# The tail of an attention and expert layer on eight cores: other banks, another order of steps, and the last deviation on two other engines

## The chip, the cores and the metric

The kernel runs on the 8 cores of one Trainium2 chip. Four sequences are split over the cores, two cores to a sequence, and no core talks to another. The metric is the device time in microseconds of the slowest core. A core has five engines with a queue each: TensorE (PE; its weight loads are shown as PEld), VectorE (DVE), ScalarE (ACT), GpSimd (POOL) and SyncE (SP), which issues DMAs. They are ordered by semaphores that the program writes out.

## The reference

For x of 4 x 1024 x 128, float32, one block of attention with 16 heads of 64 and one layer of 16 experts with top-2 routing and a shared expert, each followed by a layer norm:

```python
q, k, v = (einsum('bse,hde->bhsd', x, W) + b for W, b in ((Wq, bq), (Wk, bk), (Wv, bv)))
scores = where(causal, -inf, einsum('bhsd,bhtd->bhst', q, k) / 8)
z = einsum('bhst,bhtd->bhsd', softmax(scores) / 8, v).reshape(b, s, h * dh) @ proj   # bhsd taken as rows
x = layernorm(x + z)
topk_w, topk_idx = top_k(softmax(x @ gate_w.T), 2)       # combine: 16 weights a token, 14 of them zero
routed = einsum('tei,eih,te->th', silu(x @ w_gate) * (x @ w_up), w_down, combine)
shared = (silu(x @ ws_gate) * (x @ ws_up)) @ ws_down
out = layernorm(x + routed + shared)
```

The reshape takes (b, h, s, d) as it lies, so a core that holds 8 heads of a sequence also holds all it needs for 512 rows of output. Layer norm is (x - mean) / sqrt(var + 1e-5).

## The kernel before

A core handles 8 heads as 4 pairs (`NPAIR`), each over 8 query tiles of 128 rows (`QT`). The main loop has 64 turns (`TURNS`), one for each pair, query tile and head, and 4 more in which late steps drain. In turn t TensorE transposes the probabilities of turn t - 4 (`transposes`, into the two banks of ps_t), computes the scores of turn t into ps_s, runs a part of the weighted values of a group of two query tiles (`weighted_values`, into ps_z), and then the steps that share the bank ps_m, in the order of the list `M_USES`: projections of the next pair, the output projection (`out`), the transpose of a normed row block (`xT`), gate logits (`logits`), transposed gate weights (`wT`) and early gate and up products (`gu`). Each of these waits in `shared` until every earlier user of ps_m has been read out (`m_freed`).

ScalarE takes the exponentials and copies half of each transposed tile. VectorE takes maxima, reciprocals and the other half. GpSimd divides the probabilities by their sums and splits the expert weights. On VectorE a turn's order is: copy, maximum, reciprocal, and then what the ps_m uses of the turn before have left, such as `rows_lo`, which reads the transposed row block from ps_m.

The expert layer works on two chunks of 256 tokens (c = 0, 1) and 9 tiles of 128 hidden units (k = 0 the shared expert, k = 1 to 8 pairs of experts). For each: `gate_up` (12 products on TensorE into a bank of ps_s), `silu` (ScalarE), `gated` (VectorE: silu times up), `expert_weights` (TensorE spreads the gate weights of a pair of experts over a bank), `weighted` (VectorE multiplies them in), `down` (TensorE, 2 token tiles into ps_t). Four gate_ups of chunk 0 run early, within the last pair's turns. Chunk 0 holds row blocks 0 and 1, chunk 1 blocks 2 and 3; a block of 128 rows comes from one pair of heads. Block 3 needs the last weighted values, their exchange through `zt` and `zs` by DMA (`take_z`, `move_z`), the output projection, the first norm (`first_moments`, `deviation`, `first_norm`) and the transpose.

At the end each block goes through `add_rows`, `last_moments`, `deviation` (GpSimd adds epsilon and raises to -0.5), `last_norm` (VectorE) and a store. The gates (`gate_logits`, `gate_exp`, `gates`) take maximum, exponential, sum, division, the top eight, their indices, comparison with a count, and products, in 10 numbered parts that VectorE places between other steps.

Lines that rows name: L474 three products (gate_up among them), L606 weighted values, L618 output projection, L632 logits, L690 expert weights, L707 down, L960 `rows_lo`, L993 top eight, L1024 the last gate step, L1034 `gated`, L1041 `weighted`, L1047 `add_rows`, L1058 `last_norm`, L902 the table load for silu ahead of chunk 1.

## Time and profile before

| | |
|---|---|
| median of 3 runs | 182.02 us (181.26 to 182.43) |
| the profiled execution | 181.71 us |
| its longest span (core 0) | 180.1 us; spans of the cores 178.0 to 180.1 us |
| busy share of the span, core 0 | TensorE 90%, VectorE 67%, ScalarE 58%, GpSimd 46% |
| HBM | 24 GB/s over the span |

The span is the time from a core's first to its last instruction; the time of the execution is 1.61 us longer than the longest span. The page is that of the slowest core; a matmul's end in it is modelled, so waits and distances between starts say more than busy shares. A row of a timeline merges neighbours of one kind: start, time from the first start to the last end, engine, line, operation, what it writes and reads, count, and in brackets how long the engine was idle before and what ended that.

### The profile page before, as it was taken

The page shows a single profiled execution, that of the slowest core. Times are in us where ns is not written, and L with a number is a line of the kernel's source. Part 1 is how long each engine was busy: PE and PEld are TensorE (multiplying, and loading weights), DVE is VectorE, ACT ScalarE, POOL GpSimd, SP SyncE. Part 2 cuts the span into 40 slices and gives each one's busy share as a digit, 9 for nine tenths or more (in the row PEclk, how much of TensorE's full clock was granted, in tenths as well). Part 3 has the DMA queues.
Part 4 walks back from the last instruction along what each step waited for, and adds up shares of the span by engine and source line. Part 5 has one row for each costly group of instructions (what it writes and reads, how often), then busy time and mean ns, then how long its engine had stood idle before and what let it go on. Part 6 is the DMA issues. An engine that isn't in the chain of part 4 may idle for free.

```text
span 180.1 us, 5382 instructions; the slowest of 8 cores (178.0 to 180.1 us)
## 1 busy us (share of the span) xinstructions
PE 162.0 (90%) x1668; PEld 118.9 (66%) x1668; DVE 121.2 (67%) x316; ACT 104.6 (58%) x250; POOL 82.6 (46%) x126
## 2 busy tenths in 40 slices
PE   5679998999999899999989999999999996898790
PEld 2346576667567766765776666678677785797690
DVE  1488978886747688574778858576884615448853
ACT  3543488785758478665846866585698805026200
POOL 7499334443725345422443578979677000100303
PEclk9999999999999999999999999999999998799998
DMA  5849983203608000370720018040000004000000
GB/s 106 232 95 233 275 303 85 71 0 78 159 13 206 21 4 0 63 177 0 172 69 0 4 36 197 5 118 5 0 4 0 4 14 102 2 0 4 18 15 29
DMA packets 15323, 13.13 MB, mean 73 GB/s; under 512 B 9280, under 2 KB 11200, under 8 KB 15296
## 3 DMA queue, kind: packets, MB, share of 16 engines
q1 hardware_dynamic: 13952, 12.27, 27.4%
q10 hardware_dynamic: 1344, 0.53, 1.1%
q8 instruction: 14, 0.23, 0.5%
q14 instruction: 13, 0.11, 0.2%
HBM read 4.14 MB, written 0.26 MB: 24 GB/s over the span
## 4 chain that ended last, share of the span: by engine, by line
PE 76%; issue 6%; DVE 5%; ACT 4%; DMA 3%; POOL 2%; ACTq 1%; SPq 1%; POOLq 0%; DVEq 0%
PE ps_z L606 20%; PE ps_t L586 12%; PE ps_s L554 10%; PE ps_m L474 9%; PE ps_s L532 6%; PE ps_m L618 5%; PE ps_s L474 4%; PE ps_t L707 3%; DMA raw<-w_v 3%; ACT probs L806 2%; PE ps_s L517 2%; PE ps_z L474 1%; DVE negmax L932 1%; DVE qk L916 1%; POOL split L393 1%
## 5 line engine op out<-in xcount | busy, mean ns | idle before, releaser
L354 POOL TENSOR_SCALAR probs<-probs,rinv 128x128 f32<-128x128 f32 (+7 forms) x64 | 47.6, 747 | 53.4 <-DVE rinv L938 53.4
L932 DVE TENSOR_REDUCE negmax<-ps_s 128x1 f32<-128x128 f32 (+7 forms) x64 | 48.2, 753 | 13.0 <-PE ps_s L517 12.8
L806 ACT ACTIVATE probs<-ps_s,negmax 128x128 f32<-128x128 f32 (+7 forms) x64 | 47.7, 745 | 6.0 <-DVE negmax L932 5.1
L606 PE MATMUL ps_z<-pt,v 128*64 128x256 f32 (+1 forms) x320 | 38.4, 368 | 0.5 <-DVE pt L783 0.4
L781 ACT COPY pt<-ps_t 128x384 f32<-128x384 f32 (+5 forms) x48 | 23.0, 479 | 24.7 <-PE ps_t L586 24.5
L783 DVE COPY pt<-ps_t 128x384 f32<-128x384 f32 (+5 forms) x48 | 26.5, 553 | 13.9 <-PE ps_t L586 13.9
L586 PEld LDWEIGHTS ps_t<-ident,probs 64*128 64x128 f32 x576 | 23.6, 139 | 9.4 <-issue 8.1
L586 PE MATMUL ps_t<-ident,probs 64*128 64x64 f32 x576 | 28.9, 229 | 0.1
L554 PE MATMUL ps_s<-kq 64*128 64x320 f32 (+3 forms) x96 | 26.0, 376 | 1.9 <-ACT probs L806 1.8
L606 PEld LDWEIGHTS ps_z<-pt,v 128*64 128x64 f32 x320 | 20.9, 136 | 10.1 <-issue 1.8
L554 PE MATMUL ps_s<-qk 64*128 64x320 f32 (+3 forms) x96 | 26.2, 379 | 0.4 <-ACT probs L806 0.2
L441 POOL TENSOR_TENSOR veps<-mv,epst 128x1 f32<-128x1 f32 x8 | 1.5, 190 | 34.6 <-DVE mv L950 17.5
L554 PEld LDWEIGHTS ps_s<-kq 64*128 64x128 f32 x96 | 15.1, 186 | 3.0 <-issue 2.7
L554 PEld LDWEIGHTS ps_s<-qk 64*128 64x128 f32 x96 | 15.1, 186 | 2.7 <-issue 2.5
L474 PE MATMUL ps_m<-split 128*128 128x512 f32 x48 | 15.3, 427 | 0.9 <-POOL split L395 0.6
L532 PE MATMUL ps_s<-qk 64*128 64x128 f32 (+3 forms) x96 | 13.5, 346 | 0.8 <-DVE qk L916 0.6
L517 PE MATMUL ps_s<-hide 64*128 64x128 bf16 (+1 forms) x128 | 13.4, 208 | 0.0
L938 DVE RECIPROCAL rinv<-rowsum 128x1 f32<-128x1 f32 x64 | 10.0, 156 | 4.4 <-ACT probs L806 3.7
L474 PE MATMUL ps_s<-xn,split 128*128 128x256 f32 x84 | 12.1, 290 | 0.8 <-DVE probs L1034 0.8
L806 ACT ACTIVATION_READ_ACCUMULATOR probs<-ps_s,negmax 128x1 f32 x64 | 12.8, 200 | 0.0
L532 PEld LDWEIGHTS ps_s<-qk 64*128 64x128 f32 x96 | 8.8, 186 | 5.1 <-issue 4.7
L474 PEld LDWEIGHTS ps_s<-xn,split 128*128 128x128 f32 x84 | 10.6, 188 | 1.7 <-issue 1.5
(133 smaller groups left out, 209.3 us busy)
## 6 DMA issues: line engine op xcount, KB each, us to landing
kq<-qk SPq DMA_DIRECT2D x8, 512.0 KB, 6.2
kq<-qk SPq DMA_DIRECT2D x8, 256.0 KB, 3.6
raw<-w_gate_up SPq DMA_DIRECT2D x2, 512.0 KB, 7.3
zs<-zt SPq DMA_DIRECT2D x8, 128.0 KB, 2.4
zs<-pt SPq DMA_DIRECT2D x6, 128.0 KB, 2.4
pw<-proj SPq DMA_DIRECT2D x1, 512.0 KB, 7.7
wd<-w_down SPq DMA_DIRECT2D x1, 512.0 KB, 6.3
raw<-w_qk SPq DMA_DIRECT2D x1, 384.0 KB, 6.6
```

Source lines behind the costliest of these rows:

```text
L354: nc.gpsimd.tensor_scalar(row, row, rinv[:, h, g % RING:g % RING + 1], SCALE, ALU.mult, ALU.mult).then_inc(probs_done, 1)
L474: last = nc.tensor.matmul(bank, a[x], b[y], start=i == 0, stop=i == 2 and not open_end)
L517: last = nc.tensor.matmul(tile[:, first:P], hide[rows, version, 0, :], hide[rows, version, 1, first:P], start=False, stop=version == 1)
L532: nc.tensor.matmul(score_tile(g, h), x[rows[h], 0, qt * P:(qt + 1) * P], y[rows[h], 1, 0:w], start=i == 0, stop=False)
L554: nc.tensor.matmul(score_tile(g, h)[:, keys[s]], source[s][rows[s], x, 0, qt * P:(qt + 1) * P], source[s][rows[s], y, 1, keys[s]], start=i ...
L586: last = nc.tensor.transpose(ps_t[:, half, at:at + DH], probs[rows, head, g % RING, kt * P:(kt + 1) * P], ident[rows, rows])
L606: last = nc.tensor.matmul(ps_z[h * DH:(h + 1) * DH, i0 * P:2 * P], v[:, kt, cols], pt[:, h, gm % 2, kt, i0:2, :].rearrange("p i q -> p (i ...
L781: nc.scalar.copy(dst, src).then_inc(evac_act, 1)
L783: nc.vector.tensor_copy(dst, src).then_inc(evac_dve, 1)
L806: nc.scalar.activation(probs[:, h, g % RING, 0:w], score_tile(g, h), ACT.Exp, bias=negmax[:, h, g % RING:g % RING + 1], accum_out=rowsum[: ...
L932: nc.vector.tensor_reduce(negmax[:, h, g % RING:g % RING + 1], score_tile(g, h), AX.X, ALU.max, negate=True).then_inc(max_done, 1)
L938: nc.vector.reciprocal(rinv[:, h, g % RING:g % RING + 1], rowsum[:, h, g % RING:g % RING + 1]).then_inc(rinv_done, 1)
```

## The change

Seven edits, all in the tail:

- The transposed gate weights of chunk 0 (`wT`) move from turn 66 to turn 64.
- The last transposes (head 1 of the last query tile) go into two half banks of ps_s in place of ps_t, without the wait for the copies of those before.
- The weighted values of the last group are split by query tile (`last_values`): seven key tiles for the first and eight for the second, 128 columns each, in place of 256 columns for seven key tiles and 128 for the eighth.
- gate_up 5 and 6 move from turns 66 and 67 to behind these weighted values; `down`, `expert_weights` and gate_up of chunk 0 are interleaved anew, and the expert weights of chunk 0 get banks by a list of their own. VectorE's order of `gated` and `weighted` follows.
- In chunk 1 the expert weights of two tiles are spread into one whole bank, and VectorE multiplies two tiles by one instruction (`weighted_two`).
- The gates take the top eight from the logits in place of the divided exponentials; indices, comparison and count no longer wait for the exponential, and only two values a token are divided. There are 9 parts in place of 10.
- The norms of blocks 0 and 1 go to GpSimd. The deviations of blocks 2 and 3 are a square root with epsilon as bias on ScalarE, behind a table load, and a reciprocal on VectorE.

```diff
-WEIGHTS_TURN = TURNS + 2
+WEIGHTS_TURN = TURNS
...
-FFN_TURNS = [TURNS, TURNS + 2, TURNS + 3]
+FFN_TURNS = [TURNS]
 GATED_AT = {TURNS + 3: [0, 1]}
-SILUS_AT = {TURNS + 2: [0, 1], TURNS + 3: [2, 3]}
-LATE_GATES = [range(0, 5), range(5, 7), range(7, 8), range(8, 10), (), ()]
+SILUS_AT = {TURNS + 3: [0, 1, 2, 3]}
+LATE_GATES = [range(0, 5), range(5, 7), range(7, 9), (), (), ()]
...
+        def t_bank(u, half):
+            if u == len(T_USES) - 1:
+                return [ps_s[:, 1, 0:BANK], ps_s[:, 0, BANK:S]][half]
+            return ps_t[:, half, :]
+        def weight_bank(k):
+            right, low, first = ps_s[:, 1, BANK:BANK + CHUNK], ps_z[:, 0:CHUNK], ps_m[:, 0:CHUNK]
+            return [right, first, right, low][k - 1] if k < 5 else [low, right][k % 2]
+        def pair_bank(p):
+            return [ps_m, ps_z][p % 2][:, :]
...
-                for t in range(NPAIR):
+                for t in range(TT):
                     deviation(1, t, t + 1, var2_done, t + 1, veps2_done, rstd2_done)
+                    at_least_apart(pool, rstd2_done, t + 1, passed_pool)
+                    nc.gpsimd.tensor_scalar(ob[:, t, :], res[:, t, :], mv[:, 1, t, 0:1], rstd[:, 1, t, 0:1],
+                                            ALU.subtract, ALU.mult).then_inc(ob_early, 1)
...
+                    if u < len(T_USES) - 1:
+                        at_least(pe, evac_act, u)
+                        at_least(pe, evac_dve, u)
...
+                def last_values(i):
+                    n, m = NPAIR - 1, MT - 1
+                    copied = T_OF[STEPS - 2 + i, 1] + 1
+                    pe.wait_ge(evac_act, copied)
+                    pe.wait_ge(evac_dve, copied)
+                    if i == 0:
+                        pe.wait_ge(z_done, GROUPS - 1)
+                    for kt in range(2 * m + 1 + i):
+                        for h in range(2):
+                            cols = slice(n * P + h * DH, n * P + (h + 1) * DH)
+                            last = nc.tensor.matmul(ps_z[h * DH:(h + 1) * DH, i * P:(i + 1) * P], v[:, kt, cols],
+                                                    pt[:, h, (GROUPS - 1) % 2, kt, i, :], start=kt == 0,
+                                                    stop=kt == 2 * m + i)
+                    if i == 1:
+                        last.then_inc(pv_done, 1)
...
+                def weights_of_two(p):
+                    if p == 1:
+                        pe.wait_ge(m_freed, M_OF["wT", 1] + 1)
+                    pe.wait_ge(hid_done, ROUTED + max(p - 2, 0))
+                    for i in range(2):
+                        last = nc.tensor.matmul(pair_bank(p)[:, i * CHUNK:(i + 1) * CHUNK],
+                                                sel[:, HIDDEN[2 * p - 1 + i], :], cT[:, 1, :], start=True, stop=True)
+                    last.then_inc(b_done, 1)
...
-                for part in range(V_PARTS[-1]):
-                    weighted_values(GROUPS - 1, part)
-                for k in range(EARLY + len(FFN_TURNS), NT):
-                    gate_up(k)
-                    expert_weights(0, k - NT + 3)
-                for k in range(2):
-                    down(0, k)
-                    expert_weights(0, k + 3)
+                expert_weights(1)
+                expert_weights(2)
+                for i in range(2):
+                    last_values(i)
+                down(0, 0)
+                expert_weights(3)
+                down(0, 1)
+                gate_up(5)
+                down(0, 2)
+                gate_up(6)
+                expert_weights(4)
+                down(0, 3)
+                gate_up(7)
                 shared(("out", NPAIR - 1))
-                for k in range(2, NT - 2):
-                    if k < ROUTED - 2:
-                        expert_weights(0, k + 3)
+                gate_up(8)
+                for k in range(4, 7):
+                    expert_weights(k + 1)
                     down(0, k)
                 shared(("xT", NPAIR - 1))
-                for k in range(NT - 2, NT):
+                expert_weights(8)
+                for k in range(7, NT):
                     down(0, k)
                 shared(("logits", 1))
...
+                for p in range(1, 3):
+                    weights_of_two(p)
+                    gate_up(NT + UNROUTED + p)
+                down(1, 0)
+                for p in range(1, 3):
+                    weights_of_two(p + 2)
+                    down(1, 2 * p - 1)
+                    down(1, 2 * p)
...
+                nc.scalar.activation(warm[:, :], zeros[:, 0:2], ACT.Sqrt)
+                for t in range(TT, NPAIR):
+                    act.wait_ge(var2_done, t + 1)
+                    nc.scalar.activation(veps[:, 1, t, :], mv[:, 1, t, 1:2], ACT.Sqrt,
+                                         bias=epst[:, 0, :]).then_inc(root_done, 1)
...
-                    dve.wait_ge(m_freed, M_OF["logits", c] + 1)
-                    nc.vector.tensor_reduce(nmax[:, :, 0], logit[:, :, :], AX.X, ALU.max).then_inc(gate_steps, 1)
+                    nc.vector.tensor_reduce(logit, parts, AX.X, ALU.add).then_inc(m_freed, 1)
+                    at_least_apart(dve, m_freed, M_OF["logits", c] + 1, passed_dve)
+                    for t in range(TT):
+                        last = nc.vector.max(top[:, t, :], logit[:, t, :])
+                    last.then_inc(gate_steps, 1)
                     dve.wait_ge(gate_steps, c * GATE + 1)
-                    nc.vector.tensor_tensor(lg[:, :, :], logit[:, :, :], nmax[:, :, :].to_broadcast([P, TT, NE]),
+                    nc.vector.tensor_tensor(lg[:, :, :], ranked[:, :, 0:NE + 2],
+                                            top[:, :, 0:1].to_broadcast([P, TT, NE + 2]),
...
+                def weighted_two(p):
+                    at_least_apart(dve, su_done, NT + 2 * p + 1, passed_dve)
+                    dve.wait_ge(b_done, ROUTED + p)
+                    both = hid[1][:, HIDDEN[2 * p - 1]:HIDDEN[2 * p] + 1, :].rearrange("p j t -> p (j t)")
+                    nc.vector.tensor_tensor(both, both, pair_bank(p), ALU.mult).then_inc(hid_done, 1)
...
-                for k in range(2, NT - 1):
+                for k in range(2, 5):
                     gated(k)
-                weighted(0, 1)
-                gated(NT - 1)
-                for k in range(2, 5):
-                    weighted(0, k)
+                for k in range(1, 4):
+                    weighted(k)
+                gated(5)
+                gated(6)
+                weighted(4)
+                gated(7)
                 first_moments(NPAIR - 1)
-                for k in range(5, 7):
-                    weighted(0, k)
+                weighted(5)
+                gated(8)
+                weighted(6)
                 first_norm(NPAIR - 1)
-                for k in range(7, NT):
-                    weighted(0, k)
+                weighted(7)
+                weighted(8)
                 rows_lo(NPAIR - 1)
+                add_rows(0)
                 gate_logits(1)
-                for t in range(TT):
-                    add_rows(t)
+                add_rows(1)
                 for k in range(UNROUTED):
                     for part in LATE_GATES[k]:
                         gates(1, part)
                     gated(NT + k)
                     if k >= UNROUTED - TT:
                         last_moments(k - UNROUTED + TT)
-                for k in range(1, NT):
-                    if UNROUTED + k - 1 < NT:
-                        gated(NT + UNROUTED + k - 1)
-                    if k <= TT:
-                        last_norm(k - 1)
-                    weighted(1, k)
+                for p in range(1, PAIRS + 1):
+                    if UNROUTED + p - 1 < NT:
+                        gated(NT + UNROUTED + p - 1)
+                    weighted_two(p)
                 for t in range(TT, NPAIR):
                     add_rows(t)
                     last_moments(t)
                 for t in range(TT, NPAIR):
-                    last_norm(t)
+                    dve.wait_ge(root_done, t - TT + 1)
+                    nc.vector.reciprocal(rstd[:, 1, t, :], veps[:, 1, t, :]).then_inc(inverse_done, 1)
+                    at_least_apart(dve, inverse_done, t - TT + 1, passed_dve)
+                    nc.vector.tensor_scalar(ob[:, t, :], res[:, t, :], mv[:, 1, t, 0:1], rstd[:, 1, t, 0:1],
...
```

## Rows read from the trace of the kernel before

**Rows 1.** Cores: span and mean granted TensorE clock.

```profile
core 0: 180.1 us, clock 0.987
...
core 2: 180.0 us, clock 0.987
core 3: 179.4 us, clock 0.996
```

**Rows 2.** Core 3, TensorE in order of time: start, length (us); in brackets idle before.

```profile
136.87 0.97 PE L474 MATMUL ps_s<-xn,split 128*128 128x256 f32 x6
...
143.73 3.46 PE L606 MATMUL ps_z<-pt,v 128*64 128x256 f32 x32 [0.36 <-DVE pt L783]
...
151.09 0.36 PE L690 MATMUL ps_s<-cT,sel 128*128 128x256 f32 x1 [1.60 <-DVE raw L1041]
...
152.10 2.02 PE L618 MATMUL ps_m<-pw,zs 128*128 128x128 f32 x16
...
156.24 0.35 PE L690 MATMUL ps_s<-cT,sel 128*128 128x256 f32 x1 [0.99 <-DVE raw L1041]
...
159.07 0.59 PE L632 MATMUL ps_m<-gs,xn 128*128 128x32 f32 x4
...
163.37 1.76 PE L474 MATMUL ps_s<-xn,split 128*128 128x256 f32 x12 [0.77 <-DVE probs L1034]
...
169.76 0.35 PE L690 MATMUL ps_z<-cT,sel 128*128 128x256 f32 x1 [1.13 <-DVE probs L1041]
```

**Rows 3.** Core 3, VectorE in order of time, same columns.

```profile
137.87 0.16 DVE L938 RECIPROCAL rinv<-rowsum 128x1 f32<-128x1 f32 x1 [0.76 <-ACT probs L806]
137.97 0.29 DVE L960 TENSOR_TENSOR xn<-ps_m,xn 128x128 fp32r<-128x128 f32 x1
...
161.91 0.26 DVE L993 MAX8 top<-sc 128x8 f32<-128x16 f32 x2
...
162.81 0.42 DVE L1034 TENSOR_TENSOR probs<-bv,ps_s 128x256 f32<-128x256 f32 x1
...
164.89 0.19 DVE L1024 TENSOR_TENSOR cc<-comb,cc 128x32 fp32r<-128x32 f32 x1
...
173.94 0.29 DVE L1047 TENSOR_TENSOR x_rows<-ps_t,x 128x128 f32<-128x128 f32 x1 [0.92 <-PE ps_t L707]
...
177.16 0.35 DVE L1058 TENSOR_SCALAR x1pre<-x_rows,mv,rstd 128x128 f32<-128x128 f32 x1 [0.64 <-POOL rstd L444]
```

**Rows 4.** Core 3, ScalarE in order of time, same columns.

```profile
160.93 1.28 ACT L902 ACT_TABLE_LOAD   x1
162.22 0.20 ACT L902 ACTIVATE warm<-zeros 128x2 f32<-128x2 bf16 x1
```

**Rows 5.** Core 0, busy time by microsecond; granted clock is third from last.

```profile
152.00:153.00 1.00, 1.00 (x6) 1.00 (x6) 0.00 (x0) 0.00 (x0) 0.00 (x0) 0.50 0.00 0
...
155.00:156.00 1.00, 1.00 (x9) 0.89 (x8) 0.63 (x3) 0.00 (x0) 0.00 (x0) 0.97 0.00 0
```

**Rows 6.** Core 0, TensorE in order of time, as in rows 2.

```profile
150.41 0.36 PE L690 MATMUL ps_s<-cT,sel 128*128 128x256 f32 x1 [1.72 <-DVE raw L1041]
...
151.30 3.45 PE L618 MATMUL ps_m<-pw,zs 128*128 128x128 f32 x16
```

**Rows 7.** Core 4, TensorE in order of time, as in rows 2.

```profile
150.89 0.36 PE L690 MATMUL ps_s<-cT,sel 128*128 128x256 f32 x1 [1.75 <-DVE raw L1041]
```

**Rows 8.** Core 3, chain that ended last: start, length (us), work.

```profile
81.31 1.45 PE ps_z L606 x12
...
83.75 1.24 PE ps_z L606 x12
...
158.17 0.89 PE ps_t L707 x8
```

**Rows 9.** Core 3, groups by form: count, busy us, mean ns, idle before.

```profile
L606 PEld LDWEIGHTS ps_z<-pt,v 128*64 128x64 f32 x320 | 20.8, 136 | 10.2 <-issue 1.8
...
L783 DVE COPY pt<-ps_t 128x512 f32<-128x512 f32 x12 | 8.3, 688 | 5.2 <-PE ps_t L586 5.2
```

More of the change, by code:

```diff
@@ L277, in ffn_banks @@
             return bank[:, 0:CHUNK], bank[:, CHUNK:2 * CHUNK]
-        def weight_bank(c, k):
-            return [ps_z[:, 0:CHUNK], [ps_s[:, 1, BANK:BANK + CHUNK], ps_m[:, 0:CHUNK]][c]][k % WEIGHT_RING]
+        def t_bank(u, half):
[7 more added lines that the diff above has]
+            return [ps_m, ps_z][p % 2][:, :]
         def down_bank(t):
@@ L585, in transposes @@
                                 rows = slice(half * DH, (half + 1) * DH)
-                                last = nc.tensor.transpose(ps_t[:, half, at:at + DH],
+                                last = nc.tensor.transpose(t_bank(u, half)[:, at:at + DH],
                                                            probs[rows, head, g % RING, kt * P:(kt + 1) * P],
@@ L751, in _ @@
                 gate_up(NT + UNROUTED)
-                for k in range(1, 3):
-                    expert_weights(1, k)
-                for k in range(UNROUTED + 1, NT):
-                    gate_up(NT + k)
-                for k in range(3, 5):
-                    expert_weights(1, k)
-                for k in range(5):
-                    down(1, k)
-                    if k + 5 < NT:
-                        expert_weights(1, k + 5)
+                for p in range(1, 3):
[6 more added lines that the diff above has]
+                    down(1, 2 * p)
                 for t in range(TT):
@@ L778, in copy_probs @@
                 dst = pt[:, heads[0]:h + 1, gm % 2, 0:keys, i, half * DH:(half + 1) * DH]
-                src = ps_t[:, half, 0:len(heads) * keys * DH].rearrange("p (h k q) -> p h k q", k=keys, q=DH)
+                src = t_bank(u, half)[:, 0:len(heads) * keys * DH].rearrange("p (h k q) -> p h k q", k=keys, q=DH)
                 if is_act:
@@ L890, in _ @@
                 silu(4)
-                silu(5)
                 take_z(GROUPS - 1)
@@ L896, in _ @@
                     move_z(act, NPAIR - 1, head, 1)
-                for k in range(6, NT):
+                for k in range(5, NT):
                     silu(k)
@@ L974, in gate_logits @@
                                             ALU.subtract).then_inc(lg_done, 1)
-                GATE_PARTS = 10
+                GATE_PARTS = 9
                 def gates(c, part):
                     if part == 0:
-                        dve.wait_ge(ex_done, c + 1)
-                        nc.vector.tensor_reduce(esum[:, :, 0], ex[:, :, :], AX.X, ALU.add).then_inc(gate_steps, 1)
+                        at_least_apart(dve, gate_steps, c * GATE + 1, passed_dve)
+                        for t in range(TT):
+                            last = nc.vector.max_index(topi[:, t, :], top[:, t, :], logit[:, t, :])
+                        last.then_inc(gate_steps, 1)
@@ L983, in gates @@
                     elif part == 1:
                         dve.wait_ge(gate_steps, c * GATE + 2)
[L985 removed]
+                        nc.vector.tensor_copy(topf[:, :, :], topi[:, :, :]).then_inc(gate_steps, 1)
                     elif part == 2:
                         dve.wait_ge(gate_steps, c * GATE + 3)
[L988 to L1004 removed]
@@ L1010, in gates @@
                         last.then_inc(gate_steps, 1)
+                    elif part == 3:
+                        dve.wait_ge(ex_done, c + 1)
+                        nc.vector.tensor_reduce(esum[:, :, 0], ex[:, :, 0:NE], AX.X, ALU.add).then_inc(gate_steps, 1)
+                    elif part == 4:
+                        dve.wait_ge(gate_steps, c * GATE + 5)
+                        nc.vector.reciprocal(einv[:, :, :], esum[:, :, :]).then_inc(gate_steps, 1)
+                    elif part == 5:
+                        dve.wait_ge(gate_steps, c * GATE + 6)
+                        nc.vector.tensor_tensor(share[:, :, :], ex[:, :, NE:NE + 2],
+                                                einv[:, :, :].to_broadcast([P, TT, 2]), ALU.mult).then_inc(gate_steps, 1)
+                    elif part == 6:
+                        dve.wait_ge(gate_steps, c * GATE + 7)
+                        for i in range(2):
+                            last = nc.vector.tensor_tensor(won[:, :, i, :], hit[:, :, i, :],
+                                                           share[:, :, i:i + 1].to_broadcast([P, TT, NE]), ALU.mult)
+                        last.then_inc(gate_steps, 1)
                     elif part == 7:
                         dve.wait_ge(gate_steps, c * GATE + 8)
-                        for i in range(2):
-                            last = nc.vector.tensor_tensor(won[:, :, i, :], hit[:, :, i, :],
-                                                           top[:, :, i:i + 1].to_broadcast([P, TT, NE]), ALU.mult)
-                        last.then_inc(gate_steps, 1)
-                    elif part == 8:
-                        dve.wait_ge(gate_steps, c * GATE + 9)
                         nc.vector.tensor_tensor(comb[:, :, :], won[:, :, 0, :], won[:, :, 1, :], ALU.add)
```

66 lines of the change are left out of this document (22 added, 44 removed).

## The prediction

> **What bounds the kernel now.** I read the cores first, then one core's TensorE in order of time, and only then the other engines at the places where TensorE waits. The diff touches nothing ahead of the last four turns of attention except a few gate instructions, so the stretch that counts is from the last weighted values but one (136.9 us) to the end.
>
> The cores do not end together [rows 1]. Cores 0 and 2 are the slowest here, at a granted clock of 0.987. Core 3 ends 0.7 us sooner with an undisturbed 0.996. On core 0 the granted clock is 0.50 in the microsecond from 152 us and 0.97 in that from 155 us [rows 5]: it went from the 2.4 GHz level to the 1.2 GHz one for some four microseconds, after TensorE had waited 1.72 us for VectorE, and the output projection took 3.45 us [rows 6] against 2.02 us on core 3 [rows 2]. Core 4 waited 1.75 us at the same place [rows 7], and its clock did not fall. So the fall does not follow from the length of the wait alone. I make the sum on core 3, which sets the time as soon as cores 0 and 2 lose their fall, and treat the fall apart.
>
> On core 3 TensorE is the queue that all waits for, but it has gaps [rows 2]: 0.36 us before the last weighted values (the copy of the transposed probabilities out of the same banks), 1.60 us before the third row of expert weights (VectorE's `weighted`, which had to wait for gate and up tiles that TensorE computed only after the weighted values), 0.99 us before the seventh, then in chunk 1 0.77 us before gate_up 4 and 1.13 us before expert weights 4. The sum is 4.85 us of 42.5 us. After the last product come 3.57 us of VectorE and GpSimd, from the first `add_rows` to the end of the last norm [rows 3], and then the store.
>
> **The change part by part.** I cut core 3's tail at three places.
>
> *First part, 136.87 us to the logits at 159.07 us: 22.20 us now* [rows 2], of which 0.36 + 1.60 + 0.99 = 2.95 us are the gaps and 19.25 us are products and the short hand-overs between them. The change keeps the products. Three edits belong here.
>
> The last transposes go to banks of ps_s, so they no longer wait for the copies of the transposes before them, and the weighted values of the first query tile need only copies that are long done: the 0.36 us go.
>
> Two gate_up steps move from ahead of the last weighted values to behind them, among the `down` steps. They then lie where the 1.60 us gap was: while TensorE runs them, ScalarE's silu and VectorE's `weighted` catch up. Between the end of the last weighted values and the projection there are then four `down` (0.45 us each, half of the 0.89 us for two [rows 8]), three gate_up (0.88 us each, half of the 1.76 us for two [rows 2]) and two expert weights (one instruction each, at most 0.2 us as one of gate_up's six): some 4.8 us. The z path (copy, exchange by DMA) must fit under that. Now the projection starts without a wait 152.10 - 147.19 = 4.9 us after the weighted values end [rows 2], so that path is at most 4.9 us and the new wait is between 0 and 0.1 us. Silu 5 now stands behind the issue of that exchange on ScalarE, but TensorE needs it only for gate_up 8, after the projection. The 1.60 us go. The 0.99 us gap (moments and the deviation ahead of `weighted`) shrinks, because weights 4 to 8 are spread between gate_ups; the steps that stay behind the moments are two `weighted`, one norm and the transpose of the row, and I leave 0.4 us of it (bounds 0.1 and 1.0).
>
> The transposed gate weights move from turn 66 to turn 64, and this is a new wait. Its step in `shared` waits until all earlier users of ps_m are out, the last being `rows_lo` of the third block. That stands on VectorE behind the reciprocal of the last softmax row, which waits for ScalarE's last exponential; `rows_lo` ends at 138.26 us [rows 3]. TensorE is there at 136.87 us [rows 2]. So it stands 138.4 - 136.87 = 1.5 us with gate_up 4, the next transposes and the weighted values behind it in its queue; nothing covers it. Behind it ScalarE's next copies and the table load for silu come later by as much, but their readers are late by the same.
>
> The narrow weighted values: 7 + 8 key tiles by two heads by two instructions are 60 instructions with 128 columns, in place of 28 with 256 and 4 with 128. Twelve instructions of 256 columns take 1.45 us, twelve of which four have 128 take 1.24 us [rows 8]: a narrow one is cheaper by 0.21/4 = 0.053 us, so 0.054 us against some 0.107 us. 60 x 0.054 = 3.2 us, and 28 x 0.107 + 4 x 0.054 = 3.2 us: nothing lost or won, so long as weights load behind the products. The `down` steps, with 128 columns and twice as wide weights, run at 0.89/8 = 0.111 us [rows 8], less than the 0.136 us that one load of the narrower weights is recorded with [rows 9], so loads lie beside products there. The Trainium skill ("TensorE: Matmul & The Clock Gate", The mechanism) says that a weight load overlaps a running product only where its row group differs, and here all rows are in use. The same page of the Trainium skill (LDWEIGHTS) gives P/1.2 ns for P columns, 53 ns for 64, from which I estimate 3.2 us more for the 60 products. The rows of `down` speak against that rule; what it would do is a rival below.
>
> First part: the old 19.25 us, less some 0.25 us of drained hand-overs at the two waits that go, plus 1.5 and 0.4 us: 20.9 us. It saves 1.3 us (bounds 0.6 and 1.65).
>
> *Second part, logits at 159.07 us to the first `add_rows` of chunk 1 at 173.94 us: 14.87 us now.* Two `max` (0.26 us [rows 3]) replace one reduce over both tiles ahead of the exponential, so gate_up 4 and its 0.77 us wait come 0.1 us later. The division goes behind the maximum: fewer steps lie between `gated` 0 (162.81 us) and the finished gates, which now end at 165.08 us [rows 3], 2.3 us later; without the steps that the change moves ahead of it (cast, comparison) I get 1.9 us. The gates are then done before TensorE has finished gate_up 5 and asks for their transpose, so the short waits around that transpose and its copy go, some 0.35 us by my estimate (from 163.37 to 169.76 us [rows 2] stand 5.3 us besides the gap, against 4.9 us for five gate_ups of 0.88 us and four single instructions). The 1.13 us wait stands for a ring of two banks in which each expert weight waits for a `weighted` two before. With pairs in two whole banks and VectorE relieved (eight multiplications of 0.42 us, as `gated`'s of the same size [rows 3], become four of 0.69 us, as the copy of 512 columns takes [rows 9], and two norms leave it for GpSimd), the second pair is ready before TensorE asks for the third. VectorE finishes the fourth pair about when TensorE reaches `down` 4. So the 1.13 us go, and TensorE runs from gate_up 4 to the end. 14.87 - 1.13 - 0.35 + 0.1 = 13.5 us: it saves 1.4 us (bounds 0.3, with a wait for a pair left, and 1.75).
>
> *Third part, `add_rows` to the end.* Now the last variance goes to GpSimd for an addition and a power; the last norm starts 0.64 us after VectorE was free and ends at 177.51 us [rows 3]. After: the square root on ScalarE, for which no row stands (an activation of two elements takes 0.20 us [rows 4], I allow 0.30 us), a reciprocal of 0.16 us [rows 3] and one hand-over each. I get the norm 0.4 us sooner (bounds 0.1 and 0.5). Its table load of 1.28 us and the warming activation [rows 4] come after the last silu, behind which TensorE still has nine `down` of 0.45 us, 4 us; without that cover they would cost 1.5 us. The store stays behind the same norm.
>
> *Priced at nothing:* the gate steps of chunk 0 (VectorE is busy 67% of the span, TensorE 90%; at most 0.2 us), the early norms on GpSimd, whose stores end long before.
>
> Sum: 1.3 + 1.4 + 0.4 = 3.1 us off core 3: 179.4 - 3.1 = 176.3 us. The profiled execution took 181.71 us, 1.61 us more than its longest span: 177.9 us. The profiled one lies 0.3 us under the median of 182.02 us, inside the spread of the runs, so I add nothing.
>
> **The rivals.** *The new wait in turn 64 makes the clock fall.* The 1.5 us stand where until now products ran without a pause. For it: two of eight cores fell after a wait only a little longer. Against it: six did not, one of them with 1.75 us. A fall would lie over transposes and weighted values, all bound by TensorE, for some four microseconds at half the level: 2.0 us. On cores 0 or 2 (176.3 + 180.1 - 179.4 - 1.4 = 175.6 us otherwise) it gives 179.2 us of time, on core 3 or its like 179.9 us. Chance 0.2.
>
> *The pairs keep a wait.* A pair is freed half as often; if VectorE stays late, the 1.1 us of today remain in chunk 1: 179.0 us. Against it stands the 1.3 us that VectorE loses in work (0.6 us in the pairs, 0.7 us in the two norms of 0.35 us [rows 3]). Chance 0.12.
>
> *Loads stand bare before the narrow products.* Place: the 60 instructions. A load is recorded with 136 ns [rows 9]; if none hides, 60 x 0.136 = 8.2 us are added and the kernel takes 186.1 us, slower than before. It decides from 0.069 us per product on, as 60 of these eat the 4.1 us. For it: at 256 columns the load has twice the time to hide. Against it: `down`. Chance 0.05. (By the estimate from the Trainium skill's page "TensorE: Matmul & The Clock Gate" it would be 181.1 us.)
>
> *The change does less than it says:* the gap only moves from 149.5 to 136.9 us and the work behind the moments keeps its 1 us, with chunk 1 at its lower bound: 179.4 - 0.6 - 0.3 - 0.4 + 1.6 = 179.7 us. Chance 0.08.
>
> **How the numbers follow.** My forecast, 177.9 us, has 0.55. All three parts at their better bounds (3.9 us) give 177.1 us, and the lowest run of before lies 0.45 us under the profiled one, so the range begins at 176.6 us. It reaches up to 179.8 us, over the second and fourth rival and the first where it strikes core 0 or 2. One per cent, about what a measurement of this kernel tells from no change, is 1.8 us: faster is under 180.2 us. Faster 0.88, same 0.07, slower 0.05.
>
> **What would show it.** In the changed trace: a wait of about 1.5 us on TensorE ahead of the transpose in turn 64, ended by VectorE; 60 narrow products in 3.2 to 3.4 us; no wait over 0.5 us from there to the logits; in chunk 1 one wait of about 0.8 us before gate_up 4 and none after; the last norm some 3.2 us after the first `add_rows`; granted clock 1.0 on all cores to the end of the products. I am wrong if the narrow products take over 4 us, if the wait in turn 64 is absent, or if a core's clock falls behind it.

## The result, and the profile after

The median is 179.23 us (179.17 to 179.48, four runs) against 182.03 us (181.26 to 182.43, four runs): a ratio of 0.985, interval 0.982 to 0.989, so 1.5% faster. I had put it at 177.9 us in a range of 176.6 to 179.8 us: the sign and the range held, the likeliest case did not, and one of the signs of being wrong that I had named came: a core's clock fell behind the new wait. The time is the first rival's (179.2 us), though its number was meant for a fall on core 0 or 2, and it struck core 4.

The profiled execution took 179.17 us, 1.57 us more than its longest span. The cores of it (span, mean granted clock):

```profile
core 3: 175.9 us, clock 1.000
core 4: 177.6 us, clock 0.989
core 5: 175.2 us, clock 0.999
```

Core 3 came down by 3.5 us from its 179.4 us [rows 1], but core 4 sets the time, and it is the one with the lowest clock. In each of the four runs the longest span is 177.6 to 177.9 us, but not always on a core that fell: in the run of 179.25 us it is core 5's, 177.6 us at a clock of 0.999. Core 3's TensorE in order of time, columns as in [rows 2], to which these lines answer:

```profile
135.19 1.08 PE L622 MATMUL ps_z<-pt,v 128*64 128x256 f32 x8
137.85 0.38 PE L672 MATMUL ps_m<-ident,cc 128*32 128x128 f32 x2 [1.57 <-DVE xn L1012]
...
139.53 1.73 PE L622 MATMUL ps_z<-pt,v 128*64 128x256 f32 x16
...
142.77 3.50 PE L640 MATMUL ps_z<-pt,v 128*64 128x128 f32 x60
...
151.19 2.02 PE L651 MATMUL ps_m<-pw,zs 128*128 128x128 f32 x16 [0.58 <-DMA zs<-pt]
...
154.98 0.68 PE L751 MATMUL ps_t<-wd,raw 128*128 128x128 f32 x4 [0.38 <-DVE raw L1091]
...
157.31 0.68 PE L751 MATMUL ps_t<-wd,raw 128*128 128x128 f32 x4 [0.17 <-DVE raw L1091]
157.74 0.60 PE L665 MATMUL ps_m<-gs,xn 128*128 128x32 f32 x4
...
162.17 1.75 PE L489 MATMUL ps_s<-xn,split 128*128 128x256 f32 x12 [0.89 <-DVE probs L1084]
...
164.95 0.47 PE L733 MATMUL ps_z<-cT,sel 128*128 128x256 f32 x2
...
168.73 2.84 PE L751 MATMUL ps_t<-wd,probs 128*128 128x128 f32 x24
```

The old waits of 0.36, 1.60, 0.99 and 1.13 us are gone. New are 1.57 us ahead of the transposed gate weights (released by `rows_lo`, now L1012) and 0.58 us ahead of the output projection, released by the exchange's DMA. The wait before gate_up 4 in chunk 1 stayed, and none follows it.

The end, answering to [rows 3] and [rows 4]; first core 3's VectorE:

```profile
170.78 0.29 DVE L1104 TENSOR_TENSOR x_rows<-ps_t,x 128x128 f32<-128x128 f32 x1 [1.10 <-PE ps_t L751]
...
173.32 0.16 DVE L1200 RECIPROCAL rstd<-veps 128x1 f32<-128x1 f32 x1
173.63 0.35 DVE L1202 TENSOR_SCALAR x1pre<-x_rows,mv,rstd 128x128 f32<-128x128 f32 x1 [0.15 <-DVE rstd L1200]
```

Then its ScalarE: the table load and the warming lie under the last products, and a root takes 0.29 us (I had allowed 0.30).

```profile
167.63 1.28 ACT L955 ACT_TABLE_LOAD   x1
168.93 0.20 ACT L955 ACTIVATE warm<-zeros 128x2 f32<-128x2 bf16 x1
...
172.92 0.29 ACT L958 ACTIVATE veps<-mv,epst 128x1 f32<-128x1 f32 x1 [0.69 <-DVE mv L1111]
```

Core 4's TensorE stands at the same wait, and what follows shows the difference: its 16 weighted values take 3.26 us where core 3's take 1.73.

```profile
137.98 0.38 PE L672 MATMUL ps_m<-ident,cc 128*32 128x128 f32 x2 [1.57 <-DVE xn L1012]
...
139.67 3.26 PE L622 MATMUL ps_z<-pt,v 128*64 128x256 f32 x16
...
144.53 3.50 PE L640 MATMUL ps_z<-pt,v 128*64 128x128 f32 x60
```

Core 4 by microsecond, with the columns of [rows 5] (granted clock third from last):

```profile
138.00:139.00 1.00, 1.00 (x8) 0.85 (x8) 0.00 (x0) 0.36 (x1) 0.82 (x1) 1.00 0.00 0
139.00:140.00 1.00, 1.00 (x18) 0.81 (x18) 0.08 (x1) 0.10 (x1) 0.00 (x0) 0.85 0.00 0
140.00:141.00 1.00, 1.00 (x6) 0.47 (x4) 0.55 (x1) 0.98 (x2) 0.00 (x0) 0.50 0.00 0
...
143.00:144.00 1.00, 1.00 (x32) 1.00 (x32) 0.16 (x1) 0.56 (x2) 0.00 (x0) 0.94 0.00 0
```

From the gate weights to the last weighted values core 4 needs 144.53 - 137.98 = 6.55 us, core 3 142.77 - 137.85 = 4.92 us: the fall to the 1.2 GHz level costs 1.63 us and begins within 2 us of the wait's end.

I measure three stretches on cores whose clock did not fall in them: from the transpose of row block 2 (135.01 us before, 134.35 us after on core 3) to the logits of chunk 1; from there to the first `add_rows` of chunk 1; from there to the end of the last norm.

| stretch, us | before | after | saved | predicted |
|---|---|---|---|---|
| transpose to logits | 24.06 | 23.38 | 0.68 | 1.3 |
| logits to `add_rows` | 14.87 | 13.04 | 1.83 | 1.4 |
| `add_rows` to end of norm | 3.57 | 3.20 | 0.37 | 0.4 |

Core 3's further 0.66 us lie ahead of these stretches (135.01 - 134.35); the cores of one execution differ by more than that there (core 5 of the changed kernel is at this transpose at 133.61 us).

### The profile page after: what moved, and what is told of

It is laid out like the page before. It is cut to its first block, busy times and chain, and to the rows that moved or that the text cites. A ratio compares the mean times of both kernels' runs of the same rounds, so it can differ in the third digit from the quotient of the medians.

```text
span 177.6 us, 5418 instructions; the slowest of 8 cores (175.2 to 177.6 us)
## 1 busy us (share of the span) xinstructions
PE 162.5 (91%) x1696; PEld 119.5 (67%) x1696; DVE 120.8 (68%) x310; ACT 107.0 (60%) x254; POOL 82.5 (46%) x124
## 2 busy tenths in 40 slices
DMA packets 15324, 13.15 MB, mean 74 GB/s; under 512 B 9280, under 2 KB 11200, under 8 KB 15296
## 4 chain that ended last, share of the span: by engine, by line
PE 76%; ACT 7%; DVE 6%; issue 5%; DMA 4%; ACTq 1%; DVEq 0%
PE ps_z L622 19%; PE ps_t L602 11%; PE ps_s L569 9%; PE ps_m L489 9%; PE ps_s L547 6%; PE ps_m L651 5%; ACT probs L854 4%; PE ps_s L489 4%; PE ps_t L751 3%; DMA raw<-w_qk 2%; PE ps_s L532 2%; PE ps_z L640 2%; DVE qk L968 2%; DMA zs<-pt 2%; PE ps_z L489 2%
## 5 line engine op out<-in xcount | busy, mean ns | idle before, releaser
L829 ACT COPY pt<-ps_t 128x384 f32<-128x384 f32 (+5 forms) x47 | 22.4, 477 | 24.9 <-PE ps_t L602 24.7
L831 DVE COPY pt<-ps_t 128x384 f32<-128x384 f32 (+5 forms) x47 | 25.9, 550 | 16.4 <-PE ps_t L602 16.4
L622 PE MATMUL ps_z<-pt,v 128*64 128x256 f32 (+1 forms) x288 | 36.5, 381 | 0.1
L602 PEld LDWEIGHTS ps_t<-ident,probs 64*128 64x128 f32 x560 | 23.1, 139 | 9.5 <-issue 8.1
L602 PE MATMUL ps_t<-ident,probs 64*128 64x64 f32 x560 | 28.3, 229 | 0.1
L622 PEld LDWEIGHTS ps_z<-pt,v 128*64 128x64 f32 x288 | 18.8, 141 | 9.7 <-issue 2.4
```

The lines of the kernel that those rows point to most:

```text
L602: last = nc.tensor.transpose(t_bank(u, half)[:, at:at + DH], probs[rows, head, g % RING, kt * P:(kt + 1) * P], ident[rows, rows])
L622: last = nc.tensor.matmul(ps_z[h * DH:(h + 1) * DH, i0 * P:2 * P], v[:, kt, cols], pt[:, h, gm % 2, kt, i0:2, :].rearrange("p i q -> p (i ...
L829: nc.scalar.copy(dst, src).then_inc(evac_act, 1)
L831: nc.vector.tensor_copy(dst, src).then_inc(evac_dve, 1)
```

## The experiments

My theory after the result: the wait in turn 64 is 1.57 us on every core and can let a core's clock fall; the projection's start is set by the exchange; the pairs make the second part, the root the third. The rivals stand in each expectation. The first four kernels shared runs of the kernel before (182.76 us, 181.65 to 183.53, seven runs); the other six have one run each, beside one of 183.55 us, and count by their stretches, as these repeat within 0.1 us from core to core while a whole time moves with where a clock falls and with when the slowest core reaches the first stretch.

**The gate weights one turn later.**

```diff
-WEIGHTS_TURN = TURNS
+WEIGHTS_TURN = TURNS + 1
```

> The changed kernel with one number altered: the transposed gate weights stand in turn 65, behind the weighted values of that turn, not in turn 64. Theory A (the wait of 1.57 us in turn 64 is a pure loss, and it is what makes one core's clock fall): no wait there, the stretch from the end of the first weighted values of turn 64 to the logits shorter by 1.4 to 1.6 us on an undisturbed core, no core at the 1.2 GHz level between 136 and 144 us, and the time lower by the wait and by the fall of the slowest core, 175.8 to 176.6 us. Theory B (the wait lies beside others, such as GpSimd's division of the last probabilities or the copies on ScalarE, which come next): under 0.5 us less on an undisturbed core, 178.5 to 179.2 us. Theory C (the slowest core is slowest for another reason): the wait goes but the slowest core still stands 1.5 us behind the median core.

177.39 us (176.65 to 178.09, four runs), ratio 0.972, interval 0.966 to 0.978. Core 3's TensorE: the steps of turn 64 follow each other, and the gate weights come without a wait behind the weighted values.

```profile
134.77 1.08 PE L622 MATMUL ps_z<-pt,v 128*64 128x256 f32 x8
135.78 0.97 PE L489 MATMUL ps_s<-xn,split 128*128 128x256 f32 x6
136.69 0.65 PE L602 MATMUL ps_t<-ident,probs 64*128 64x64 f32 x14
137.27 1.74 PE L622 MATMUL ps_z<-pt,v 128*64 128x256 f32 x16
138.93 0.39 PE L672 MATMUL ps_m<-ident,cc 128*32 128x128 f32 x2
```

The first stretch is 21.86 us, 1.52 us shorter on every core, and no clock falls there in this profile; spans are 173.9 to 175.1 us. That is Theory A's stretch, but not its time: 175.8 to 176.6 us were expected, and only the profiled execution, 176.65 us, comes near. Of the 1.84 us under the changed kernel 1.52 us are the plain wait. Falls elsewhere stay: in this profile core 1 is at a granted clock of 0.50 from 9 to 11 us, far ahead of the edit, and in two of the other executions the slowest core has a mean clock of 0.984, for which no trace is kept. No kernel measured here is clearly faster.

**The same wait, longer.** The gate weights ahead of the weighted values in turn 64, so that their 1.08 us no longer stand before the wait.

```diff
+                    if turn == WEIGHTS_TURN:
+                        shared(("wT", 0))
                     for gm, part in V_AT.get(turn, ()):
                         weighted_values(gm, part)
                     for use in M_AT[turn]:
-                        shared(use)
+                        if use != ("wT", 0):
+                            shared(use)
```

> The changed kernel with the wait in turn 64 made longer: the transposed gate weights stand ahead of the first weighted values of turn 64, not behind them, so the wait begins some 1 us sooner and ends at the same moment. All else as in the changed kernel. If the fall of the clock follows the wait, more cores than one fall behind a wait of 2.6 us, at the same place, each losing 1.5 to 2 us more, and the time goes to 180 us or more. If the wait has nothing to do with it, every core is 1.0 us later and no more cores fall than in the changed kernel: 180.2 us, with one core or none fallen.

182.91 us (one run), spans 176.9 to 181.4 us. The wait is 2.59 us on all cores. Core 2's TensorE behind it, undisturbed:

```profile
139.20 0.38 PE L672 MATMUL ps_m<-ident,cc 128*32 128x128 f32 x2 [2.59 <-DVE xn L1015]
139.62 1.08 PE L622 MATMUL ps_z<-pt,v 128*64 128x256 f32 x8
```

Core 3's, at the lower level from the first product:

```profile
138.57 0.58 PE L672 MATMUL ps_m<-ident,cc 128*32 128x128 f32 x2 [2.59 <-DVE xn L1015]
139.09 1.98 PE L622 MATMUL ps_z<-pt,v 128*64 128x256 f32 x8
```

Six of eight cores fell there (all but 2 and 5), against three of 64 in the eight traces that keep the short wait (core 4 of the changed kernel, and two cores with half the exchange, below). The undisturbed stretch is 24.62 us, the fallen ones 25.96 to 27.13 us, so a fall costs 1.3 to 2.5 us. The longer wait brings more falls, in one run of this kernel; which core falls, the runs don't say. The longest span, core 4's, also holds a fall at 13 to 15 us, ahead of the edit.

**Work put under the wait for the exchange.**

```diff
                 gate_up(7)
+                gate_up(8)
                 shared(("out", NPAIR - 1))
-                gate_up(8)
```

> The changed kernel with the last gate_up of chunk 0 ahead of the output projection, not behind it. In the changed kernel TensorE waits 0.58 us there for the exchange by DMA. If the exchange is what the projection waits for, gate_up 8 (0.8 us) covers the wait, which becomes zero, and the stretch to the logits shortens by 0.5 to 0.6 us: 178.6 to 178.8 us. If gate_up 8 has to wait for its bank (VectorE must have read gate_up 5), or the projection's end sets the chain of moments that follows, the gain is under 0.2 us.

178.99 us (178.76 to 180.75, four runs), ratio 0.983, interval 0.975 to 0.990. Core 3's TensorE: no wait ahead of the projection, and one of 1.08 us behind the moments.

```profile
143.69 3.50 PE L640 MATMUL ps_z<-pt,v 128*64 128x128 f32 x60
152.10 2.02 PE L651 MATMUL ps_m<-pw,zs 128*128 128x128 f32 x16
155.88 0.68 PE L751 MATMUL ps_t<-wd,raw 128*128 128x128 f32 x4 [1.08 <-DVE raw L1091]
```

The projection starts 8.41 us after the last weighted values start, as in the changed kernel (8.42 us), and the waits behind the moments grow from 0.38 + 0.17 to 1.08 us: the stretch is 23.34 us, 0.04 us less. Covering the wait is worth nothing; the path under it is the limit. Both edits together:

> Both edits: gate weights in turn 65 and gate_up 8 ahead of the projection. If theory A and the cover of the exchange both hold, the gains add: 175.2 to 176.0 us, 6 us under the kernel before. If the exchange is the bound once TensorE is sooner, the second edit adds nothing to the first.

177.82 us (176.95 to 179.9, four runs), ratio 0.971, interval 0.965 to 0.978; the first stretch is 21.82 us, against 21.86 us for the first experiment alone. It adds nothing. In the execution of 179.9 us, which the ratio leaves out, core 7 was at a granted clock of 0.50 from 12 to 18 us, far ahead of both edits.

**Half of the exchange.** One DMA a queue in place of two, for the last block; the other head's half is left out, so the output is not the reference's.

```diff
-                    for head in range(2):
+                    for head in range(2 if n < NPAIR - 1 else 1):
...
-                    pe.wait_ge(z_moved, (n + 1) * 64)
+                    pe.wait_ge(z_moved, (n + 1) * 64 - (32 if n == NPAIR - 1 else 0))
...
-                for head in range(2):
-                    move_z(act, NPAIR - 1, head, 1)
+                move_z(act, NPAIR - 1, 0, 1)
```

> The changed kernel, but of the last row block's exchange only one head's half is moved (one DMA on each of the two queues in place of two; the projection then reads old data for the other head, so part of the output is not the reference's). In the changed kernel the projection starts 4.92 us after the last weighted values end and TensorE waits 0.58 us for the exchange. Theory A, the exchange's second DMA on each queue is the link that sets when the projection starts: issue of the first pair is over some 0.6 us sooner, so the projection starts 0.3 to 0.6 us sooner, its wait is 0.3 us or less, and since projection, moments and transpose follow it the first part (row transpose to logits, 23.38 us) becomes 0.3 to 0.6 us shorter. Theory B, what sets it is the copy and the fixed time of a single DMA, whatever is moved: the projection keeps its start within 0.1 us and the part stays at 23.3 to 23.4 us.

Core 5's TensorE: the projection starts 150.41 - 146.22 = 4.19 us after the last weighted values end, in place of 4.92, and without a wait.

```profile
142.72 3.50 PE L640 MATMUL ps_z<-pt,v 128*64 128x128 f32 x60
150.41 1.95 PE L651 MATMUL ps_m<-pw,zs 128*128 128x128 f32 x16
```

The stretch is 22.60 us, 0.78 us less, a little more than Theory A allowed. So the DMA behind the first on each queue sets the projection's start and with it the end of the first part. (Cores 3 and 4 fell behind the wait in turn 64 here, and their stretches are 24.29 and 24.21 us.) In the changed kernel the two issues on ScalarE's queue take 1.42 us, and on core 3 the chain of work that ended last runs through them (start, length, work):

```profile
142.84 3.45 PE ps_z L640 x60
147.62 3.44 DMA zs<-pt
151.19 2.04 PE ps_m L651 x16
```

The kernel before stood at the same limit: on its core 3 the last of these DMAs lands at 151.96 us, 0.14 us ahead of the projection. Whether issue or transfer is the limit was not separated: halving the exchange halves both.

**The last weighted values whole**, 256 columns for seven key tiles, as before, with the new banks for the transposes kept.

```diff
-                for i in range(2):
-                    last_values(i)
+                for part in range(V_PARTS[-1]):
+                    weighted_values(GROUPS - 1, part)
```

> The changed kernel, but the last weighted values whole: 256 columns for seven key tiles and 128 for the eighth, as before, behind the copies of both last transposes. If narrow products cost no more than half of wide ones, TensorE's products take 3.4 us as now, and only the copies are waited for: the projection starts 0.3 to 0.7 us later. If weights load bare before narrow products, the whole ones are faster and the projection starts sooner.

Core 3's TensorE; the wait for the copies is back, at 0.79 us:

```profile
143.55 3.46 PE L622 MATMUL ps_z<-pt,v 128*64 128x256 f32 x32 [0.79 <-DVE pt L831]
```

The stretch is 24.19 us, 0.81 us longer, a little over what I expected. Whole (3.46 us) and split (3.50 us) products cost the same; the split pays by what it need not wait for.

**Single expert weights in chunk 1.** The pairs undone, with banks and order of the kernel before for them; gates and norms stay changed.

```diff
-                for p in range(1, 3):
-                    weights_of_two(p)
-                    gate_up(NT + UNROUTED + p)
-                down(1, 0)
-                for p in range(1, 3):
-                    weights_of_two(p + 2)
-                    down(1, 2 * p - 1)
-                    down(1, 2 * p)
...
+                for k in range(1, 3):
+                    weights_of_one(k)
+                for k in range(UNROUTED + 1, NT):
+                    gate_up(NT + k)
+                for k in range(3, 5):
+                    weights_of_one(k)
+                for k in range(5):
+                    down(1, k)
+                    if k + 5 < NT:
+                        weights_of_one(k + 5)
```

> The changed kernel, but chunk 1 with single expert weights in a ring of two half banks and single multiplications, in the order of the kernel before; gates and early norms stay as changed. The stretch from the logits to the first add_rows of chunk 1 took 14.87 us before and 13.04 us after. If the pairs removed the wait of 1.13 us, it comes back here (0.9 to 1.2 us before the fourth expert weights) and the stretch is 14.0 to 14.3 us. If VectorE's relief by the norms removed it, the stretch stays under 13.4 us.

Core 3's TensorE has the old wait again, before the fourth expert weights:

```profile
168.33 0.35 PE L746 MATMUL ps_z<-cT,sel 128*128 128x256 f32 x1 [1.01 <-DVE probs L1112]
```

The second stretch is 14.41 us, 1.37 us longer, 0.1 us over what I expected: 1.01 us are this wait; the other 0.36 us, by difference, I take for hand-overs around it.

**Two early norms back on VectorE**, between the multiplications of the pairs.

```diff
-                    at_least_apart(pool, rstd2_done, t + 1, passed_pool)
-                    nc.gpsimd.tensor_scalar(ob[:, t, :], ...
...
+                    if p <= TT:
+                        at_least_apart(dve, rstd2_done, p, passed_dve)
+                        nc.vector.tensor_scalar(ob[:, p - 1, :], ...
```

> The changed kernel, but the two early norms back on VectorE (0.35 us each), at their places of before. If VectorE has slack between the pairs, the stretch from the logits to add_rows stays at 13.0 us. If VectorE sets the pairs' pace, it grows by up to 0.7 us, to 13.7 us, with a new wait of TensorE ahead of the third pair or of a down.

The second stretch is 13.11 us, 0.07 us longer, with no new wait. VectorE has that room.

**The old gate steps**, ten parts with the division ahead of the top eight.

```diff
-LATE_GATES = [range(0, 5), range(5, 7), range(7, 9), (), (), ()]
+LATE_GATES = [range(0, 5), range(5, 7), range(7, 8), range(8, 10), (), ()]
```

> The changed kernel, but the gates with the steps of before (division ahead of the top eight, 10 parts). If the finished gates are what TensorE's transpose waits for, it comes 0.3 to 0.5 us later and the stretch from the logits to add_rows is 13.3 to 13.5 us; the wait before gate_up 4 may shrink by 0.1 us. If TensorE reaches the transpose later than the gates are done in any case, the stretch stays at 13.0 us or is 0.1 us shorter.

The second stretch is 13.15 us, 0.11 us longer and between the two cases of the expectation, the first 0.10 us longer; the wait before gate_up 4 is 0.77 us again in place of 0.89. From gate_up 4 to the first expert weights it takes 2.98 us in place of 2.78.

**The old tail**: deviations of blocks 2 and 3 by GpSimd.

```diff
-                nc.scalar.activation(warm[:, :], zeros[:, 0:2], ACT.Sqrt)
-                for t in range(TT, NPAIR):
-                    act.wait_ge(var2_done, t + 1)
-                    nc.scalar.activation(veps[:, 1, t, :], mv[:, 1, t, 1:2], ACT.Sqrt, ...
...
+                for t in range(TT, NPAIR):
+                    deviation(1, t, t + 1, var2_done, t + 1, veps2_done, rstd2_done)
```

> The changed kernel, but the deviations of blocks 2 and 3 are again GpSimd's addition and power, without the square roots, their table load and the reciprocals. Theory A, the third part's gain is the root's: from the first add_rows of chunk 1 to the end of the last norm 3.5 to 3.6 us in place of 3.20, the wait ahead of the last norm again 0.6 us for GpSimd, the parts before it unchanged within 0.05 us. Theory B, the gain comes from the early norms having left VectorE, or from elsewhere: 3.2 to 3.3 us.

Core 3's VectorE, first `add_rows` and last norm of chunk 1:

```profile
171.14 0.29 DVE L1101 TENSOR_TENSOR x_rows<-ps_t,x 128x128 f32<-128x128 f32 x1 [1.09 <-PE ps_t L753]
...
174.36 0.35 DVE L1197 TENSOR_SCALAR x1pre<-x_rows,mv,rstd 128x128 f32<-128x128 f32 x1 [0.62 <-POOL rstd L456]
```

174.71 - 171.14 = 3.57 us, as before the change; the second stretch stays at 13.03 us. The third part's gain is the root's alone. The whole time of this kernel, 179.18 us, shows nothing of the 0.37 us: in it the slowest core is at 177.5 us with a clock of 0.995, in the changed one at 177.6 us with 0.989.

## Why the prediction was right or wrong

*The new wait in turn 64: its size and its chance right, the rest luck.* 1.57 us against 1.5 forecast. I gave the fall behind it a chance of 0.2. The traces bear that out: of the eight kernels that keep this wait, two show a fall behind it, on three of 64 cores. Two of eight cores, as behind the 1.60 to 1.75 us of before [rows 2, 6], would, were the cores independent, leave an execution without a fall only with a chance of 0.75^8 = 0.1; six of the eight had none. That a wait at this place brings falls is shown by its length: none of 16 cores fell there in the two traces without it, three of 64 behind 1.57 to 1.66 us, six of eight behind 2.59 us, the last in one run.

In the profiled execution core 4 lost 1.63 us (2.0 forecast), and 177.6 + 1.57 = 179.17 us; without that loss core 0's 176.3 us would be the longest span and the time 177.9 us. By my own sum a fall on core 4 would have given 179.1 - 3.1 + 2.0 + 1.6 = 179.6 us, so the agreement with 179.2 us is luck.

*Core 3 "sets the time as soon as cores 0 and 2 lose their fall": not so.* The fall doesn't explain the other executions: core 5 sets the time of 179.25 us at a clock of 0.999, and the kernel with the old tail took 179.18 us without a fall in turn 64. The cores reach the first stretch at different times. With the old gates, on two cores without a fall (0, then 4):

```profile
136.27 0.33 PE L659 MATMUL ps_m<-ident,x 128*128 128x128 f32 x1
133.34 0.33 PE L659 MATMUL ps_m<-ident,x 128*128 128x128 f32 x1
```

That kernel's core 0 has the longest span, 178.0 us, at a clock of 1.000. I had put this spread at nothing in the sum; what makes it, and what held core 5 back, stays open.

*"The 1.60 us go": this step failed too.* The gap that I removed stood between the last weighted values and the projection, and so did the exchange. That interval was 4.9 us before and is 4.92 us after. I saw that the path is "at most 4.9 us" and took the wait as at most 0.1 us because some 4.8 us of work would cover it; it came out at 0.58 us with 4.3 us of work (146.27 to 150.61 us). Even with enough work, as the third experiment had, nothing is won: a wait that vanishes from TensorE's queue beside a path of equal length leaves the end where it was. The first stretch splits so: transpose to the end of the last weighted values 12.18 to 11.92 us (the two gate_ups and the 0.36 us went, the 1.57 us and two expert weights came), the exchange 4.9 to 4.92 us, projection to logits 6.97 to 6.55 us. That is 0.26 + 0 + 0.42 = 0.68 us, in place of 1.3 and near my lower bound of 0.6.

*What is left behind the moments* was put at 0.4 us and is 0.38 + 0.17 us.

*The narrow products* were right: 3.2 us forecast, 3.50 us measured, 0.04 us more than the whole ones. Core 3's groups by form (count, busy us, mean ns, idle before) show why the third rival fell:

```profile
L640 PE MATMUL ps_z<-pt,v 128*64 128x128 f32 x60 | 3.5, 274 | 0.0
...
L640 PEld LDWEIGHTS ps_z<-pt,v 128*64 128x64 f32 x60 | 3.3, 137 | 0.1
```

60 loads of 137 ns, 8.2 us if bare, lie within the 3.5 us of the products, and overlap one another as well. The Trainium skill ("TensorE: Matmul & The Clock Gate", The mechanism) has it in a list that a load overlaps running products only where the row group differs, and in the text above that list also where it goes into the background weight buffer. These rows contradict the list's rule, as all rows are in use here.

*The second part* was under-sized: 1.83 us against 1.4, above my bound of 1.75. Its term "the 1.13 us go" stands for pairs that give 1.37 us, since the hand-overs around the wait go too. The kernel with single weights splits the rest: 14.87 to 14.41 us, 0.46 us, came with gates and norms while the weights were single. In it the gates' 0.35 us are 0.31 (from gate_up 4 to the first expert weights 3.10 us before, 2.79 there), and the 0.1 us for two maxima is 0.12 (from the logits to gate_up 4, 4.30 and 4.42 us). The other 0.27 us, 0.12 of them in the wait before the fourth expert weights (1.13 to 1.01 us), I could not put to an edit. With the pairs in place the gates are worth less: the old ones cost 0.11 us in all, and the norms 0.07 us. The second rival, a wait kept by the pairs, did not come.

*The third part* was right: 0.37 us against 0.4, as the root (0.29 us) and the reciprocal (0.16 us) took the place of GpSimd's addition and power (0.19 and 0.55 us), with 1.28 us of table load covered. The wait just ahead of the last norm went from 0.64 to 0.15 us [rows 3].

So two misses in the parts, 0.6 us too much in the first and 0.4 us too little in the second, nearly cancel (2.88 us against 3.1), which is luck. The 1.3 us between 177.9 and 179.2 us are, in the profiled execution, the fall on one core; in the others they are not settled.

## What to carry to other kernels

Before a gap on the busiest engine is booked as a gain, measure what runs beside it: where a transfer spans the same interval, only the transfer's own shortening moves the end. A wait moved into a stretch that ran without one costs first its own length on every core, and then, where one of many cores sets the time, the chance that any core's clock falls behind it (two of eight executions here); it was best given back, by one turn (0.985 became 0.972). Pairs of banks that let one engine run ahead were worth more here (1.37 us) than the wait that they removed (1.13 us).

## What was not expected

The same wait, met in the same execution, sets the clock back on some cores and not on others: three of 64 behind 1.57 us, six of eight behind 2.59 us. Behind the longer wait a fallen core lost another 1.3 to 2.5 us, from half of the wait's length to nearly all of it. The clock did not fall at once behind the shorter wait: core 4 still ran its next products at the 2.4 GHz level for over a microsecond, while behind the longer one the first product was already slow (0.58 in place of 0.38 us).
